# Attention values computed transposed in four column tiles, and brought back to rows by a 0/1 product

### Which function is being tuned?

```python
attn = softmax(einsum('bhid,bhjd->bhij', q, k) / sqrt(HD))
mod = attn * coh[..., None]
mod = mod / (mod.sum(-1, keepdims=True) + 1e-08)
mod = (1.0 - fi) * mod + fi * fa[:, None, :, None]
out = einsum('bhij,bhjd->bhid', mod, v).transpose(0, 2, 1, 3).reshape(Bb, Ss, Ee)
return out @ Wout.T + bout
```

### What does the change do?

The two sides of the value product are exchanged: 32 columns of `v_aug` (the 9 of the head and 23 that aren't used) are stationary, and the head's transposed probabilities stream. Four heads write the four 32-partition quarters of one bank, so that a half's eight heads fill 256 columns of bank 0 or 1. VectorE copies them to SBUF (`oT_heads`), and four products with the constant 0/1 matrix `sel` put the 9 columns of each head back with tokens on the partitions, at the old place in bank 6. Both halves wait for both evictions, since the results lie in the banks that the transposes used. The transposes of the next sequence wait for the copies, and VectorE makes the copies just before the second subtraction of the next sequence. `sel` adds 104 columns to the first load.

```diff
+        oT_heads = junk[:, 0:512]
...
             def transposes(b, q):
                 pe.wait_ge(s_E, 2 * b + q + 1)
                 wait(pe, s_ET, 2 * b + q)
+                wait(pe, s_O, 2 * b)
...
             def values(b, q):
-                pe.wait_ge(s_ET, 2 * b + q + 1)
-                for g in range(8):
-                    h = 8 * q + g
-                    m = mm(bank(6, 9 * h, 9 * h + WIDE), ET[q][:, P * g:P * g + P], v_aug[:, 9 * h:9 * h + WIDE])
+
+                pe.wait_ge(s_ET, 2 * b + 2)
+                for j in range(2):
+                    for c in range(FG):
+                        g = FG * j + c
+                        h = 8 * q + g
+                        m = mm(banks[CD * c:CD * c + CD, q, P * j:P * j + P], v_aug[:, 9 * h:9 * h + CD],
+                               ET[q][:, P * g:P * g + P])
                 m.then_inc(s_pv, 1)
+
+            def gather(b, q):
+
+                pe.wait_ge(s_O, 2 * b + q + 1)
+                for j in range(2 * q, 2 * q + 2):
+                    m = mm(bank(6, 9 * FG * j, 9 * FG * j + WIDE), oT_heads[:, P * j:P * j + P], A("sel"))
+                if q == 1:
+                    m.then_inc(s_sel, 1)
...
                 pe.wait_ge(s_v, b + 1)
+                values(b, 0)
+                values(b, 1)
                 pe.wait_ge(s_tl, b + 1)
                 wait(pe, s_x1, b)
                 mm(bank(6, 384, 512), ones, v_aug[:, 0:9 * NH].rearrange("p (h d) -> p h d", d=9)[:, :, 0:HD]).then_inc(s_vs, 1)
-                values(b, 0)
                 if more:
                     coherence(b + 1)
-                values(b, 1)
+                gather(b, 0)
+                gather(b, 1)
...
+            def keep_values(b, q):
+
+                v.wait_ge(s_pv, 2 * b + q + 1)
+                v.tensor_copy(oT_heads[:, 256 * q:256 * q + 256], bank(q, 0, 256)).then_inc(s_O, 1)
+
             def shifted_scores(b):
                 row_max(b, 0)
+                minus_max(b, 0)
                 row_max(b, 1)
-                minus_max(b, 0)
+                keep_values(b - 1, 0)
+                keep_values(b - 1, 1)
                 minus_max(b, 1)
...
                 if b == B - 1:
                     centre_last(B - 2)
                     centre(3)
+                    keep_values(b, 0)
+                    keep_values(b, 1)
...
-                v.wait_ge(s_pv, 2 * b + 2)
+                v.wait_ge(s_sel, b + 1)
...
+        sel=_np.pad(_np.kron(_np.eye(FG, dtype=f32), _np.eye(CD, HD + 1, dtype=f32)), ((0, 0), (0, WIDE - 9 * FG))),
```

More of the change, by code:

```diff
@@ L45 @@
 COLS_A = dict(wqT=128, wkT=128, wvT=128, bq=1, bk=1, head4=4, woT=128, wc1T=128, wc2T=16,
-              we2T=128, peT=128, ident=128, bout=1, bc1=1, be1=1, gamma=16, beta=16, keysT=512)
+              we2T=128, peT=128, ident=128, bout=1, bc1=1, be1=1, gamma=16, beta=16, sel=WIDE, keysT=512)
 COLS_L = dict(b1=16, b2=16, bf=32, wgr=8, rms=1, wgf=8)
@@ L239, in program @@
         s_S, s_mx, s_D, s_E, s_T, s_ET, s_pv = (sem("att_" + n) for n in ("S", "mx", "D", "E", "T", "ET", "pv"))
+        s_O, s_sel = sem("att_O"), sem("att_sel")
         s_zd, s_rz, s_on, s_os, s_ostore = sem("s_zd"), sem("s_rzatt"), sem("s_on"), sem("s_os"), sem("s_ostore")
```

### What does the profiler show before the change?

The page is one execution under the profiler, slowest core; times in us unless marked ns, Lnnn a source line. Parts: engine busy times, 40 slices in busy tenths (PEclk is TensorE's granted clock), DMA queues, the critical chain, the costliest instruction groups (busy, mean ns, idle before and its releaser), DMA issues.

```text
span 797.1 us, 14545 instructions
## 1 busy us (share of the span) xinstructions
PE 762.6 (96%) x5186; PEld 681.3 (85%) x5186; DVE 548.3 (69%) x1479; ACT 574.2 (72%) x985; POOL 315.6 (40%) x230
## 2 busy tenths in 40 slices
PE   4999999998976999999999999999999999999998
PEld 3888888887964789899998998999998899899887
DVE  3577667559459967977896697779769765843522
ACT  2667667529978688978887897789789788653343
POOL 2122222049997364516635460763546171000000
PEclk9999999998998999999999999999999999999999
DMA  8930000000000000000000000000000000000000
GB/s 308 340 101 2 1 2 2 1 2 0 2 0 1 2 1 5 4 2 1 8 1 1 1 8 1 1 8 1 2 2 7 1 1 8 1 1 4 5 1 7
DMA packets 11015, 16.85 MB, mean 21 GB/s; under 512 B 664, under 2 KB 6976, under 8 KB 10688
## 3 DMA queue, kind: packets, MB, share of 16 engines
q1 hardware_dynamic: 10944, 15.93, 6.2%
HBM read 14.88 MB, written 1.05 MB: 20 GB/s over the span
## 4 chain that ended last, share of the span: by engine, by line
PE 89%; DVE 6%; issue 3%; ACT 2%; DMA 1%; POOL 0%; DVEq 0%; SPq 0%; ACTq 0%; POOLq 0%
PE banks L459 82%; PE banks L498 4%; PE banks L681 2%; DVE W_both L1392 1%; ACT region L989 1%; DVE acc L1537 1%; DMA region<-in_pC 1%; PE banks L514 0%; DVE W_both L1195 0%; DVE HF L1398 0%; ACT region L995 0%; PE banks L713 0%; DVE pairs L1356 0%; DVE top_keys L1351 0%; DVE PT L1489 0%
## 5 line engine op out<-in xcount | busy, mean ns | idle before, releaser
L401 POOL TENSOR_TENSOR region<-sim 128x1024 f32<-128x1024 f32 x128 | 260.8, 2066 | 99.7 <-DVE top_keys L1349 63.2
L1051 ACT ACTIVATE HF<-banks,lpack 128x256 f32<-128x256 f32 x256 | 105.6, 480 | 55.4 <-PE banks L459 54.5
L989 ACT ACTIVATE region<-region,neg_thr 128x1024 f32<-128x1024 f32 x128 | 143.8, 1153 | 0.0
L1392 DVE SCALAR_TENSOR_TENSOR W_both<-region,rz_rel,W_both 128x1024 f32<-128x1024 f32 x98 | 137.7, 1405 | 1.7
L459 PE MATMUL banks<-HF,w_sb 128*128 128x256 f32 x512 | 124.4, 387 | 7.5 <-DVE HF L1398 7.4
L459 PEld LDWEIGHTS banks<-f_sb,HF 128*128 128x128 f32 x1024 | 123.7, 192 | 3.4
L995 ACT ACTIVATE region<-region,dtop 128x1024 f32<-128x1024 f32 x114 | 125.4, 1142 | 0.0
L459 PE MATMUL banks<-f_sb,HF 128*128 128x128 f32 x1024 | 124.5, 275 | 0.0
L459 PE MATMUL banks<-cT,f_sb 128*128 128x256 f32 x512 | 122.7, 382 | 0.1
L459 PEld LDWEIGHTS banks<-HF,w_sb 128*128 128x128 f32 x512 | 95.2, 194 | 19.8 <-DVE HF L1398 8.5
L459 PEld LDWEIGHTS banks<-cT,f_sb 128*128 128x128 f32 x512 | 92.1, 190 | 16.3 <-issue 2.9
(11 more groups left out here) (165 smaller groups left out, 1010.7 us busy)
## 6 DMA issues: line engine op xcount, KB each, us to landing
w_sb<-in_w SPq DMA_DIRECT2D x1, 2048.0 KB, 12.9
f_sb<-in_f SPq DMA_DIRECT2D x1, 2048.0 KB, 15.8
region<-in_wq SPq DMA_DIRECT2D x1, 1024.0 KB, 9.3
region<-in_wqT SPq DMA_DIRECT2D x1, 1024.0 KB, 11.4
w_sb<-in_w SPq DMA_DIRECT2D x1, 1024.0 KB, 8.5
out_x<-acc_f SPq DMA_DIRECT2D x16, 64.0 KB, 1.6
region<-in_pA SPq DMA_DIRECT2D x1, 796.5 KB, 4.3
x1T_all<-in_xT SPq DMA_DIRECT2D x1, 768.0 KB, 8.3
```

What stands on the lines that cost most here:

```text
L401: pool.tensor_tensor(S[a][h].rearrange("p (i j) -> p i j", i=NK), sim[a][:, h, :].unsqueeze(2).broadcast_to([P, NK, NK]), sim[a][:, PH + h ...
L989: act.activation(S[a][h], S[a][h], ACT.Prelu, bias=neg_thr[t % 4][:, h:h + 1], alpha=STEEP).then_inc(h_L, 1)
L1051: m = act.activation(HF[e % 2][:, f, :], bank(2 + b, 256 * (f % 2), 256 * (f % 2) + 256), ACT.Gelu_apprx_tanh, bias=L("bf", 4 * e + f, 4 * ...
L1392: v.scalar_tensor_tensor(W[a], S[a][h], rz_rel[a][:, h:h + 1], W[a], ALU.mult, ALU.add).then_inc(h_w, 1)
```

### What were the times without the change?

| | before |
|---|---|
| median of three runs | 799.05 us (798.32 to 799.29) |
| the profiled execution: its time, its span | 798.92 us, 797.1 us |
| mean granted TensorE clock | 0.989 of full speed |
| busy share of the span | TensorE 96%, its weight loads 85%, ScalarE 72%, VectorE 69%, GpSimd 40% |
| the attention loop | about 24 to 158 us of the span |

### What was predicted before the run?

TensorE's stream was taken to bound the kernel before, a new loop of 8.25 us after: 0.23 us less per round, 3.5 us over 15 rounds, perhaps 0.5 us more at the last, giving 795 us, between 788 and 809.

### What happened to the run time?

Change in run time: -1.2%.

The changed kernel takes 789.77 us (789.51 to 790.51) where the kernel before takes 799.17 us in the same runs. The ratio is 0.9881, with a 95% interval from 0.9863 to 0.9899. The profiled execution took 790.0 us, with a span of 788.2 us, 8.9 us less than before. The time lies in the predicted range; the gain, 9.4 us, is more than twice the 4 us that were forecast.

The account below looks back on a forecast made before the run.

Parts of the forecast that it names:

- its load of 128 columns: In the value products before the change: each pass costs about 0.12 us, as it loads a full 128x128 stationary tile.
- That TensorE was the limit: In the attention stage before the change: TensorE's own stream sets the pace, busy 8.46 us of each 8.48 us.
- That the saving doesn't all count: In the attention round: TensorE's work falls to about 6.8 us, but a new loop holds the round at 8.25 us.
- The sum: Over the new loop, from one second eviction to the next: 7.0 us plus the values' time, or 8.25 us.
- the time of the values: In the new loop: the value products take about 1.25 us if the four column tiles overlap; break-even is 1.5 us.
- The handoffs and the second copy: In the new loop, between second eviction and second subtraction: handoffs 0.25 us, second copy 0.4 us (an estimate).
- The term of the second exponential: In the new loop, on ScalarE behind the second subtraction: 1.1 us.
- The last term: In the new loop, from ScalarE's copy of the values to the end of the next second eviction: 4.0 us.
- The rate of the small loads: In the value products: 32 small loads at 0.039 us each are the limit, taken from the scores' four row tiles.
- The drain at changes of tile shape: On TensorE, at each change of tile shape: a drain could use up the gain, with break-even at 1.5 us for the values.
- a value time near 0.9 us: In the value products: perfect overlap of the column tiles would give about 789 us.
- 0.5 us of gain: At the last round of the attention stage: perhaps 0.5 us more gain, beyond the 3.5 us over 15 rounds.

### Why the direction was right and the size was not

**The main cause.** The kernel is 9.4 us faster because TensorE's stream set the pace of the attention loop, 8.46 us busy in a round of 8.48 us, and the value products became cheap: the four column tiles overlap, and the sixteen products of a round take 1.04 us instead of 3.9 us. With all of them put into one column tile they took 3.61 us and the kernel 829.5 us. The way back to rows costs TensorE about 0.9 us of that saving again (an estimate: eight of the twelve passes between 99.29 and 100.61 us of the trace after). A pass before the change took 0.12 us, which the prediction put down to its load of 128 columns. With loads of 32 columns, but all in one column tile, a pass still took 0.113 us, so the smaller load alone doesn't make the passes cheap.

**That TensorE was the limit** was right. With half of the value products left out of the kernel before, the round fell from 8.48 to 6.95 us and the time to 777.3 us. VectorE's new order alone left the kernel before at 799.5 us (ratio 1.0014, 0.9998 to 1.0029).

**That the saving doesn't all count** was right, and for the reason given. TensorE's work fell by 1.49 us a round (8.46 to 6.97), about as much as with half of the products left out (1.64), but the round fell by 0.77 us instead of 1.53 us. The other half is lost to a loop that the change makes: both halves of the values wait for the second eviction, the copies wait for the values, and the second subtraction, the second exponential, ScalarE's copy of the values, and the two evictions of the next sequence follow one after another. When the values were made 2.57 us longer by putting them into one column tile, the round grew by 2.55 us. With ScalarE's copy and tanh, about 0.4 us, taken out of that loop the kernel took 785.6 us and the round 7.39 us.

**The sum is what failed.** The round was put at 7.0 us (6.95 us before rounding) plus the time of the values, 1.25 us, so 8.25 us; it is 7.71 us. Nearly every term of the loop was too long, the values most of all. Term by term, from the starts in the trace after:

| step of the loop | predicted, us | measured, us |
|---|---|---|
| end of second eviction to second subtraction: handoffs, values, second copy | 1.90 | 1.62 (98.14 to 99.76) |
| second subtraction to second exponential | 1.2 | 1.25 (to 101.01) |
| second exponential to ScalarE's copy of the values | 1.1 | 0.96 (to 101.97) |
| that copy to the end of the next second eviction | 4.0 | 3.88 (to 105.85) |

The largest miss is the first line. The values took 1.04 us, not 1.25 us: their limit had been put at one small load per 0.039 us, the pace of the scores' loads, but the 32 loads took 0.84 us, 0.026 us each. The handoffs and the second copy took 0.58 us, not 0.65 us. The second copy by itself:

```profile
99.42 0.42 DVE L1219 COPY region<-banks 128x256 f32<-128x256 f32 x1
```

It starts 0.06 us after the last value product has ended in the records (98.28 + 1.08), and the second subtraction starts 0.34 us after it. The term of the second exponential was a duration where a start was wanted: instructions that follow each other on ScalarE start about 0.1 us before the one ahead has ended in the records (1.06 us long, 0.96 us apart). The last term had been read from starts, and came out 0.12 us shorter for a reason that no run isolates. Each miss is small, but together they are 0.5 us of a round whose gain had been put at 0.23 us: the difference of two nearly equal sums carries the error of all terms. The rate of the small loads had been guessed from row tiles, whose loads have 128 columns and not 32. What sets the pace of 1.04 us is open, since the loads fill only 0.84 us of it. The prediction also gave about 789 us for a value time near 0.9 us. That this is close to the 789.8 us measured is luck: with 1.04 us for the values its sum still gives 8.04 us a round.

The Trainium skill, "TensorE: Matmul & The Clock Gate", Part 3 (Packing small matmuls), gives 2.38 times for three column tiles with 512 columns, and this trace agrees in kind, with 3.5 times for four tiles with 128 columns (3.61 to 1.04 us).

The drain at changes of tile shape, named as what could use up the gain, is small here. The weight loads pause for 0.20 us behind the values and 0.17 us ahead of the scores, and the latter stood in the trace before too. The Trainium skill, "TensorEngine Tiling (Array Packing)", Key Properties, says that a change of the tiling mode drains TensorE; these pauses are the most that the trace shows of it.

**The rounds do not all gain alike.** By the starts of the first transposes, the stage reached its second round 0.77 us earlier than before (30.48 against 31.25 us), 9.99 us earlier at its fifteenth (131.58 against 141.57) and 10.22 us earlier at its sixteenth (139.30 against 149.52). Thirteen rounds at 0.77 us each would give 10.0 us in the middle, and 9.2 us came of it: in one round three extra products of VectorE (1.4 us, for the keys) lengthen the loop to 8.51 us, since VectorE's order is now on it. Behind the stage 8.9 us are left, because the last round loses 1.3 us again, where 0.5 us of gain had been forecast. The loss comes first: both kernels wait there for VectorE to finish the sequence before, and the lead is down to 8.88 us when TensorE goes on (142.91 against 151.79). What follows adds up to nothing. The rows are those of TensorE's loads there, first after, then before:

```profile
142.91 0.14 PEld L529 LDWEIGHTS banks<-region 128*128 128x128 f32 x1 [1.90 <-DVE region L1312]
...
146.83 0.81 PEld L461 LDWEIGHTS banks<-G_both,region 128*32 128x32 f32 x32 [0.16 <-issue]
...
147.84 3.42 PEld L461 LDWEIGHTS banks<-region 128*128 128x128 f32 x30 [0.20 <-issue]
...
151.10 0.23 PEld L529 LDWEIGHTS banks<-region 128*128 128x128 f32 x1
```

```profile
151.79 0.14 PEld L514 LDWEIGHTS banks<-region 128*128 128x128 f32 x1 [0.76 <-DVE region L1286]
...
154.26 3.65 PEld L459 LDWEIGHTS banks<-region,G_both 128*128 128x128 f32 x32
...
157.84 2.31 PEld L459 LDWEIGHTS banks<-region 128*128 128x128 f32 x20
...
159.99 0.22 PEld L514 LDWEIGHTS banks<-region 128*128 128x128 f32 x1
```

Up to the values the changed kernel needs 3.92 us, 1.45 us more than before, at a lower clock (below). The values give back 2.57 us (1.01 against 3.58 us), and the work behind them, with the 0/1 products, takes 1.11 us more (3.26 against 2.15 us).

### What carries over to other kernels?

Narrow stationary sides in separate column tiles did overlap here (1.04 us for sixteen products, 3.61 us in one tile), so a product with few useful columns is worth exchanging where TensorE's stream sets the round. Then look for the loop that the exchange closes: here the results had to wait for both evictions and stood ahead of the next subtraction, and half of the relief went there. Forecast such a loop by the starts of instructions in the trace rather than their durations, and take the gain as uncertain by the sum of all its terms' errors: here 0.5 us in a round whose gain had been put at 0.23 us.

### What did the runs show of the hardware?

The granted clock fell in the last round of the changed kernel, where it held before. The busy times there (stretch, length, busy us and instructions of TensorE, its weight loads, VectorE, ScalarE and GpSimd, granted clock, DMA), first after, then before at the same place of the program:

```profile
140.40:142.90 2.50, 0.81 (x6) 0.62 (x6) 2.29 (x9) 1.17 (x2) 0.00 (x0) 1.00 0.02 7
142.90:146.83 3.93, 3.88 (x19) 3.72 (x20) 0.47 (x2) 2.25 (x6) 0.00 (x0) 0.57 0.00 0
146.83:147.90 1.07, 1.07 (x34) 0.87 (x33) 0.36 (x1) 1.06 (x2) 0.00 (x0) 1.00 0.00 0
```

```profile
149.41:151.79 2.38, 1.81 (x17) 1.62 (x15) 2.17 (x9) 1.15 (x2) 0.46 (x1) 1.00 0.00 0
151.79:155.00 3.21, 3.18 (x27) 3.05 (x28) 0.63 (x3) 2.24 (x6) 0.00 (x0) 1.00 0.00 0
```

After, TensorE was busy for 0.81 of 2.50 us while it waited for VectorE to finish the sequence before. Then it ran mostly at 1.2 instead of 2.4 GHz (0.57 on the mean): the transposes of the last four heads took 1.06 us, where they had taken 0.60 us before. Before, it had been busy for 1.81 of 2.38 us at that place, and the clock stayed at its full level. From there to the value products the changed kernel needed 3.92 us, the kernel before 2.47 us. So about 1.5 us of TensorE's relief went to the lower clock in this round (an estimate: the passes there are nearly the same in both kernels). Over the whole execution the mean granted clock is 0.989 in both kernels. That the longer wait is what lowered the clock is argued, not shown: it was not tried whether work put into that wait would hold it.
